# Content scores of the far tiles: eight 128-column matmuls by heads, with the reorder done by ScalarE at eviction

### What does this kernel compute?

```python
scores = jnp.einsum('bhld,bhrd->bhlr', Q, K) * scale
scores = scores + jnp.einsum('bhld,lrd->bhlr', Q, rel_k)   # rel_k = relative_k[rel_pos]
attn = jax.nn.softmax(scores, axis=-1)
out = jnp.einsum('bhlr,bhrd->bhld', attn, V)
out = out + jnp.einsum('bhlr,lrd->bhld', attn, rel_v)
```

### Which lines change?

For the 7 distances outside the band (3 to 9) each head's content product is one matmul of 128 columns and no longer two of 64. It writes 128 consecutive PSUM columns, so the tile in PSUM stands by heads, and ScalarE reads it in the order of query block, head and query when it evicts it. In SBUF the tile is as before. The 9 band distances stay as they were.

```diff
+        def far_product(h):
+            heads = out.rearrange("p a b h l -> p (a b h l)")
+            return nc.tensor.matmul(heads[:, h * P:(h + 1) * P], kt[:, m % NK, h * P:(h + 1) * P], qst[:, g2, h * P:(h + 1) * P],
+                                    start=(h % 4 == 0), stop=(h % 4 == 3), skip_group_check=True)
...
-        for h in range(HH - 1):
-            product(h)
-        if in_band(i, k):
-            relative()
-        product(HH - 1).then_inc(S["scored"], 1)
+        if k in BANDS:
+            for h in range(HH - 1):
+                product(h)
+            if in_band(i, k):
+                relative()
+            product(HH - 1).then_inc(S["scored"], 1)
+        else:
+            for h in range(HH):
+                last = far_product(h)
+            last.then_inc(S["scored"], 1)
...
+            def by_query(dst, m, near):
+
+                if near:
+                    nc.scalar.activation(dst, spp[:, m % 2], ACT.Copy).then_inc(S["stored"], 1)
+                else:
+                    heads = spp[:, m % 2].rearrange("p a b h l -> p (a b h l)").rearrange("p (h q l) -> p q h l", h=HH, l=4)
+                    nc.scalar.activation(dst.rearrange("p a b h l -> p (a b) h l"), heads, ACT.Copy).then_inc(S["stored"], 1)
...
-                nc.scalar.activation(slot(g2, SCORE[m]), spp[:, m % 2], ACT.Copy).then_inc(S["stored"], 1)
+                by_query(slot(g2, SCORE[m]), m, SCORE[m] in BANDS)
```

### Where does the old version spend its time?

The page is one execution under the profiler, slowest core; times in us unless marked ns, Lnnn a source line. Parts: engine busy times, 40 slices in busy tenths (PEclk is TensorE's granted clock), DMA queues, the critical chain, the costliest instruction groups (busy, mean ns, idle before and its releaser), DMA issues. The chain is left out here.

```text
span 4027.1 us, 213508 instructions
## 1 busy us (share of the span) xinstructions
PE 3059.6 (76%) x89508; PEld 2534.6 (63%) x89508; DVE 3023.6 (75%) x3608; ACT 2283.4 (57%) x2697; POOL 814.2 (20%) x1300
## 2 busy tenths in 40 slices
PE   3775664648888888788888878888887888888823
PEld 2333443337777777677777767777776677777612
DVE  3665544149888789998887899887788988887847
ACT  1111221037776667776666687766667776666723
POOL 0112222101112222122111112111111211111241
PEclk9887786769999999999999999999999899999966
DMA  5675122254444444454444455444444444444353
GB/s 90 151 171 158 53 62 89 80 179 127 126 126 112 113 113 127 127 131 121 112 113 111 112 129 134 119 115 108 110 114 122 130 124 119 114 117 111 79 161 104
DMA packets 568888, 474.74 MB, mean 118 GB/s; under 512 B 204502, under 2 KB 437199, under 8 KB 567717
## 3 DMA queue, kind: packets, MB, share of 16 engines
q1 hardware_dynamic: 530086, 446.44, 42.6%
q0 software_dynamic: 37888, 15.08, 1.7%
HBM read 390.13 MB, written 73.30 MB: 115 GB/s over the span
## 5 line engine op out<-in xcount | busy, mean ns | idle before, releaser
L1115 ACT ACTIVATE slots<-spp 128x1024 f32<-128x1024 f32 x1024 | 1048.9, 1025 | 884.1 <-PE spp L919 883.1
L1193 DVE TENSOR_TENSOR mxr<-mxr,slots 128x1024 f32<-128x1024 f32 x896 | 1093.5, 1220 | 303.3 <-ACT slots L1115 299.4
L1199 DVE TENSOR_TENSOR slots<-slots,mb 128x1024 f32<-128x1024 f32 x1024 | 1246.1, 1218 | 41.0 <-ACT mb L1126 37.6
L1119 ACT ACTIVATE slots<-slots 128x1024 f32<-128x1024 f32 x1024 | 1082.8, 1058 | 2.8 <-DVE slots L1199 2.2
L1174 POOL DMA_DIRECT2D relative_sums<-rsum x1024 | 578.3, 565 | 2489.8 <-DVE rsum L1220 2353.9
L928 PE MATMUL spp<-qbd,tks 128*128 128x64 f16 x23040 | 792.1, 192 | 82.9 <-issue 81.9
L966 PE MATMUL pvps<-slots,vt 128*17 128x128 f32 x16384 | 645.6, 276 | 198.1 <-ACT slots L1119 82.8
L928 PEld LDWEIGHTS spp<-qbd,tks 128*128 128x128 f16 x23040 | 734.4, 97 | 96.6 <-issue 95.7
L919 PE MATMUL spp<-qst,kt 102*128 102x64 bf16 x16384 | 675.7, 195 | 100.6 <-DVE qbd L1211 41.4
L919 PEld LDWEIGHTS spp<-qst,kt 102*128 102x128 bf16 x16384 | 564.9, 99 | 204.0 <-issue 195.6
L957 PE MATMUL ro<-tvs,slots 128*32 128x64 f32 x30720 | 581.7, 222 | 118.2 <-issue 102.3
(11 more groups left out here) (167 smaller groups left out, 2172.7 us busy)
## 6 DMA issues: line engine op xcount, KB each, us to landing
kt<-k_parts SPq DMA_DIRECT2D x1024, 192.0 KB
vt<-v_rows SPq DMA_DIRECT2D x1024, 68.0 KB, 2.7
qbd<-q_pair SPq DMA_DIRECT2D x128, 256.0 KB
kt<-in_sel SPq DMA_DIRECT2D x1024, 12.0 KB
relative_sums<-rsum POOLq DMA_DIRECT2D x1024, 4.0 KB, 2.4
v_rows<-vs SPq DMA_DIRECT2D x48, 272.0 KB, 3.7
q_parts<-part SPq DMA_DIRECT2D x96, 128.0 KB, 2.0
k_parts<-part SPq DMA_DIRECT2D x96, 128.0 KB, 2.0
```

The lines of the kernel that those rows point to most:

```text
L1115: nc.scalar.activation(slot(g2, SCORE[m]), spp[:, m % 2], ACT.Copy).then_inc(S["stored"], 1)
L1119: nc.scalar.activation(slot(g2, USE[m]), slot(g2, USE[m]), ACT.Exp).then_inc(S["prob"], 1)
L1193: nc.vector.tensor_tensor(mx[:], mx[:], slot(g2, SCORE[m]), ALU.max).then_inc(S["mxd"], 1)
L1199: nc.vector.tensor_tensor(tile, tile, mb[:, g2], ALU.subtract).then_inc(S["sub"], 1)
```

### How fast was the old version?

| | |
|---|---|
| median of three runs | 4014.4 us (4011.36 to 4022.05) |
| the profiled execution | 4028.8 us, span 4027.1 us |
| TensorE matmul busy | 3059.6 us, 76% |
| TensorE weight load busy | 2534.6 us, 63% |
| VectorE busy | 3023.6 us, 75% |
| ScalarE busy | 2283.4 us, 57% |
| mean granted clock of TensorE | 0.925 |

### What happened to the run time?

Run time went down by 1.5%.

The changed kernel took 3960.0 us (median of 7 runs, 3949.8 to 3967.3), the kernel before 4019.8 us beside it; the ratio is 0.985, with a 95% interval of 0.983 to 0.987. That is 60 us less, four times the 15 us that were forecast, and 0.03 us outside the range.

What follows compares the result with a forecast made beforehand. TensorE was taken to set the attention stage's pace, with no engine full. Matmul time saved 10 us and issue gaps 13 us; about two thirds of these 23 us, 15 us, reach the end: 3999 us, range 3960 to 4020.

Steps and rivals of the forecast that it cites:

- the 15 us that were forecast: Whole kernel: about two thirds of 23 us saved on TensorE was let reach the end, giving 3999 us.
- What bounds the stage: Attention stage: no engine is full, but TensorE sets the pace, 46.5 us a group; VectorE is nearly as busy.
- The matmuls' own time: Content matmuls of 448 tiles: 8 of 128 columns take 0.45 us against 0.47, saving 10 us in all.
- ScalarE's reordered read: ScalarE's evictions: should cost nothing, judged from a strided copy with runs of 17; runs of 4 were the doubt.
- The slower way out: ScalarE's 448 evictions: runs of 4 cost half as much again, some 40 us show, 4050 us; slower given 0.12.
- The issue gaps: TensorE's idle time in attention, 207 us: shrinks 4% with 16 fewer instructions a tile, 13 us over 64 groups.
- The two thirds that reach the end: Whole kernel: of 23 us saved, 15 us reach the end, as VectorE and the exponentials take up some.

Runs made afterwards that it cites:

- The run with 49 blocks fewer: Kernel before, tile layout and plain eviction kept, with 2 matmuls of 512 columns in each far tile, not 16 of 64: 3866.6 us, ratio 0.979.

### Why was the prediction right in direction and wrong in size?

**The main cause.** The change made the kernel 60 us faster because it takes 7168 of TensorE's instructions out of the stream, and TensorE in this stage often stands still for the next block of 256. Of the idle stretches that end 1.2 to 1.7 us after a block has landed, 292 of 311 stand a multiple of 256 instructions apart, as the steps from block to block do. Per group of 46 us, this idle time fell from 5.22 to 4.25 us, which is 62 us over the 64 groups. Three runs isolate it. With only the number of matmuls in a far tile cut from 16 to 2, layout and eviction as before and the same 1024 columns (with the keys of the wrong heads for most of them), the kernel took 0.979 of the time, although the far tile itself was only 0.03 us shorter (13 us in all). With all matmuls kept but half their columns left out, TensorE was busy for 31 us less and the kernel took 0.999 of the time (0.997 to 1.001). And with the new layout and the reordering eviction but still 16 matmuls a tile it took 1.000.

**What bounds the stage: right as far as it went.** The forecast let TensorE set the pace and put its idle time mostly down to "issue", 207 us of 2000. VectorE and ScalarE worked as long as before (3024 and 3019 us, 2283 and 2281), so the gain came from TensorE's side. What it left out is that the arrival of TensorE's instructions, and not its work alone, makes that pace.

**The matmuls' own time: the saving was right.** It was put at 0.47 against 0.45 us a far tile, 10 us in all. The timelines show 0.56 and 0.54 from start to next start, and TensorE was busy for 2.9 us less over the span.

**ScalarE's reordered read: right.** It was forecast from a copy with runs of 17 elements that it would cost nothing, with doubt at runs of 4. The reordering eviction took 1022 ns, the plain one 1028. The slower way out, in which it took half as much again, did not come.

**The issue gaps: the step that failed.** The forecast had the right term in its sum and the wrong size for it. These gaps were taken to shrink in proportion to the instructions: 4% fewer, 4% of 207 us, 13 us over all groups. By the rows of waits they shrank by 21% a group, 4.79 to 3.76 us, which is 66 us; the term was sized five times too small. A gap of this kind isn't a fee on every instruction. It is what is left when TensorE has used up its instructions before the next block is there. When 16 waits of 68 ns each were put into every far tile, TensorE used its instructions up more slowly, and with the same 700 blocks this idle time was 2.41 us a group and not 4.14. In the kernel before, 463 blocks came from 1400 to 3400 us. For 222 of them TensorE waited, and for the next one too, and these pairs lay a median of 4.11 us apart. Where supply sets the pace like this, an instruction less is worth its share of the blocks' spacing, by estimate 4.11 us / 256 = 16 ns, and not its share of the gaps. The estimate for the change is 28 blocks x 4.11 us = 115 us if supply set the pace throughout, and 55 us at 222 blocks in 463; 60 came. The run with 49 blocks fewer gave 81 of at most 201. The Trainium skill (Runtime: NRT & Kernel Launch, Instruction fetch mechanics) has instructions arrive in blocks of 16 KiB, 256 instructions each, and the trace agrees: 28 transfers of 16384 bytes fewer for 7168 instructions. The same section of the Trainium skill holds the cost of crossing a block boundary to be "mostly hidden", as instructions are issued more slowly than they come; this trace does not bear that out for TensorE, whose gaps behind landed blocks were 226 us of 2000.

**The two thirds that reach the end: too few for the gaps, too many for the matmuls.** The forecast let a third of the gain be lost to VectorE and the exponentials. The gaps behind landed blocks and the time fell nearly one for one: by 0.97 and 0.91 us a group with the change, by 1.43 and 1.41 with two wide matmuls in the old layout. Of the 36 us of TensorE's own time that half the columns took away, only 4 (between -2 and 11) reached the end. The range, 3960 to 4020 us, was drawn round 15 us and had no case in which the supply of instructions was a limit of its own. Such a case belonged there, as the rows of waits showed gaps of up to 3.6 us before products that waited for no other engine.

### What carries over to other kernels?

When TensorE's idle time before matmuls is put down to "issue", look at the queue of instruction blocks: if gaps end a constant time (here about 1.4 us) after a block has landed, and stand a multiple of 256 instructions apart, count instructions, not columns. Fewer and wider matmuls then pay (here 60 us for 7168 instructions, 8 ns each, with the same columns), while shorter ones with the same count do not. Size such a gain between nothing and the blocks saved times the spacing of the blocks that TensorE waited for (here 4.1 us), and let the range hold both cases. Here 28 blocks gave 54 to 60 us and 49 gave 81, about half and two fifths of that bound.

### What did the runs show of the hardware that was not expected?

- TensorE's instruction blocks were never closer together than 3.2 to 3.3 us in any run, although moving one took only 1.0 to 1.1 us.
- With the same 700 blocks, the kernel before took 4020 us in the runs of the result and 3951 to 3955 in those of the experiments. TensorE's idle time that ends 1.2 to 1.7 us after a landed block was 5.22 us a group in the first. In the experiments it was 4.14 in the kernel with the new layout and the old matmuls, which took as long as the kernel before; 1.08 x 64 = 69 us is as much as the whole difference. A block's move took a median of 1.12 us in the first and 1.04 in the second. So two sets of runs of one program differed by this idle time; why it was longer in the first is not known.
- A semaphore wait that is long fulfilled, as an instruction of its own between two matmuls, took TensorE 68 ns (16 of them a far tile: 1.63 against 0.54 us).
- Matmuls of 32 columns ran only a little quicker than those of 64: 18 in a row, of which 16 were shortened, took 0.54 us and not 0.62.
